# A vision-tower layer on eight cores: three PSUM banks for projections instead of two, three for scores instead of four, and projections emptied one slot later

### Which function is being tuned?

```python
def reference(x, cls_tok, ...):
    h = tok(x)                                  # state-space features: 32 x 256 tokens x 256 channels
    h = concatenate([cls_tok, h], axis=1)       # a class row in front: 257 tokens
    h = h + attn(layernorm(h))
    h = h + ffn(layernorm(h))

def attn(x):                                    # 16 heads of 64
    xn = ln_w * (x - mean) / sqrt(var + 1e-5) + ln_b
    q, k, v = xn @ Wq, split(xn @ Wkv)
    q, k = rmsnorm(q) * q_gamma * 8, rmsnorm(k) * k_gamma * 8      # per head
    return (softmax(q @ k.T) @ v) @ Wo

def ffn(x):                                     # 64 gates of 16 inner units
    s = x @ Win + bin_
    return (einsum(relu(s[..., None] * W1 + b1), W2) + b2) @ Wout + bout
```

### Which lines change?

- Front jobs take banks 3, 5 and 6 in turn; scores take banks 0 to 2. A pair of score products for heads h and h+1 therefore waits until the exponential of head h-2 is done, where it was h-3.
- For images 1 to 3, a front job's product stays in its slot. ScalarE's copies and squares of it come at the start of the next slot, ahead of that slot's attention ("early"). VectorE's remainders and copies come in the next slot, right behind that slot's maxima ("late"). For image 0 both stay where they were.
- The first key jobs, the sums of squares, the two powers on GpSimd and the scaling of keys move one slot later in most places (one power by two slots). The turning of the keys (`kt0` to `kt3`) keeps its slots.
- In the last image the output projection uses banks 1 and 2 and the turned `z` bank 0, with the waits on exponentials that this needs.

```diff
-NEXT_FRONT = [("lc", -4, "act"), ("xt", -4, "dve"), ("k00", -3, "act"), ("k01", -2, "act"), ("qt0", 2, "dve"),
+NEXT_FRONT = [("lc", -4, "act"), ("xt", -4, "dve"), ("k00", -2, "act"), ("k01", -1, "act"), ("qt0", 2, "dve"),
...
-SUM_SLOTS = [(0, 0, 5, 6)] + [(-2, -1, 7, 8)] * (BATCHES - 1) + [()]
-
-RK_SLOTS = [(0, 6)] + [(0, 9)] * (BATCHES - 1)
-RQ_SLOTS = [(2, 10)] + [(5, 12)] * (BATCHES - 1)
-SCALE_SLOTS = [(1, 7)] + [(3, 10)] * (BATCHES - 1)
+SUM_SLOTS = [(0, 0, 5, 6)] + [(0, 1, 8, 9)] * (BATCHES - 1) + [()]
+
+RK_SLOTS = [(0, 6)] + [(2, 10)] * (BATCHES - 1)
+RQ_SLOTS = [(2, 10)] + [(6, 13)] * (BATCHES - 1)
+SCALE_SLOTS = [(1, 7)] + [(4, 11)] * (BATCHES - 1)
...
-               6: ((0, 9), (0, 10)), 7: ((1, -4),), 8: ((1, -3),), 9: ((1, -2), (1, -1), (1, 0), (1, 1))}
+               6: ((0, 9), (0, 10)), 7: ((1, -4),), 8: ((1, -3), (1, -2)), 9: ((1, -1), (1, 0)),
+               10: ((0, 18), (1, 1), (1, 2))}
...
-SCORE_BANKS = 4
+SCORE_BANKS = 3
+FRONT_BANKS = 3, 5, 6
...
-    {"ot0": 6, "ot1": 6, "ot2": 6, "ot3": 6, "pt": 3, "wo": 0, "z2t": 2, "s": 3, "y": 4}]
+    {"ot0": 6, "ot1": 6, "ot2": 6, "ot3": 6, "pt": 3, "wo": 1, "z2t": 0, "s": 3, "y": 4}]
...
+    behind = []
     for b in range(BATCHES):
         for slot in range(HEADS):
+            order += [("early", f, n) for f, n in behind]
             order.append(("attention", b, slot))
+            order += [("late", f, n) for f, n in behind]
+            start = len(order)
...
+            behind = [(f, n) for kind, f, n in order[start:] if kind == "front" and f > 0]
...
-        front = Jobs(FRONT_ORDER, lambda i, b, name: psum[5 + i % 2], s["front_ready"],
+        front = Jobs(FRONT_ORDER, lambda i, b, name: psum[FRONT_BANKS[i % len(FRONT_BANKS)]], s["front_ready"],
...
-            return psum[t][:, 0:DIM] if b.add == BATCHES - 1 else psum[7][:, t * DIM:(t + 1) * DIM]
+            return psum[1 + t][:, 0:DIM] if b.add == BATCHES - 1 else psum[7][:, t * DIM:(t + 1) * DIM]
...
                     if b.add == BATCHES - 1:
-                        wait(pe, s["exp_done"], b, 2 * HEADS, 2 * (HEADS - 2))
+                        wait(pe, s["exp_done"], b, 2 * HEADS, 2 * (HEADS - 1))
...
+                    if b.add == BATCHES - 1:
+                        wait(pe, s["exp_done"], b, 2 * HEADS, 2 * HEADS)
                     keep_clock(bank, SPARE_Z2[b.add])
...
             def front_work(b, slot):
                 if slot == LC_EXP_SLOT and b.add > 0:
                     front_job(b, "lc")
+                if b.add == 0:
+                    empty_banks(b, slot)
+
+            def empty_banks(b, slot):
                 for n in in_slot(FRONTS[b.add], slot):
                     if n in SPLIT or (b.add, n, "act") in FRONT_ORDER and n != "lc":
                         front_job(b, n)
 
-            images(act, attention, front_work, back_work, gates=gates, directions=cls.scalar)
+            images(act, attention, front_work, back_work, gates=gates, directions=cls.scalar, early=empty_banks)
...
+                if b.add == 0:
+                    empty_banks(b, slot)
+
+            def empty_banks(b, slot):
                 for n in in_slot(FRONTS[b.add], slot, "dve"):
                     front_job(b, n)
...
-            images(dve, attention, front_work, back_work, pre_work, gates, class_rows.vector, cls.vector)
+            images(dve, attention, front_work, back_work, pre_work, gates, class_rows.vector, cls.vector,
+                   late=empty_banks)
```

More of the change, by code:

```diff
@@ L1125, in tensor @@
             if slot == 0:
-                for b, name, _ in FRONT_ORDER[-2:]:
+                for b, name, _ in FRONT_ORDER[-3:]:
                     self.front.wait_copied(pe, At(b), name)
@@ L1311, in images @@
         def images(eng, attention, front_work, back_work, pre_work=nothing, gates=nothing, rows=nothing,
-                   directions=nothing):
+                   directions=nothing, early=nothing, late=nothing):
             work = {"attention": attention, "front": front_work, "back": back_work, "pre": pre_work, "gates": gates,
+                    "early": early, "late": late,
                     "rows": lambda b, slot: rows(eng, slot), "class": lambda b, part: directions(eng, part)}
@@ L1631, in back_job @@
                     if b.add == BATCHES - 1 and j == 0:
-                        for f, job, _ in FRONT_ORDER[-2:]:
+                        for f, job, _ in FRONT_ORDER[-3:]:
                             front.wait_copied(pe, At(f), job)
```

### What does the profiler show before the change?

How to read it: one execution, slowest core, us unless ns; L and a number is a source line. 1 busy time by engine, 2 the same in 40 slices (tenths; PEclk the granted TensorE clock), 3 DMA queues, 4 the chain that set the end, 5 groups by cost and what they waited for, 6 DMA issues and landing times.

```text
span 353.2 us, 8278 instructions; the slowest of 8 cores (343.3 to 353.2 us)
## 1 busy us (share of the span) xinstructions
PE 286.2 (81%) x2923; PEld 207.5 (59%) x2923; DVE 265.5 (75%) x806; ACT 242.5 (69%) x618; POOL 201.6 (57%) x178
## 2 busy tenths in 40 slices
PE   2598176889594879988999988889998888999865
PEld 1597164364363457665767656667856677876522
DVE  5799999653873972798788699899767884675685
ACT  4798345042994593898767899796889995378423
POOL 7499991053389386359577739826764853063020
PEclk9999999998996695998999999899999895899978
DMA  6995012550213625141545235323432342165000
GB/s 164 253 338 174 0 70 75 61 39 3 59 32 77 74 60 92 30 91 35 116 62 85 65 87 53 74 61 90 91 92 61 82 97 64 32 121 122 0 30 30
DMA packets 76689, 28.63 MB, mean 81 GB/s; under 512 B 72404, under 2 KB 74712, under 8 KB 76520
## 3 DMA queue, kind: packets, MB, share of 16 engines
q1 hardware_dynamic: 76504, 28.07, 37.0%
q10 hardware_dynamic: 144, 0.03, 0.0%
HBM read 9.21 MB, written 2.10 MB: 32 GB/s over the span
## 4 chain that ended last, share of the span: by engine, by line
PE 33%; DVE 19%; ACT 18%; issue 8%; POOL 7%; DMA 1%; DVEq 0%; ACTq 0%; POOLq 0%; SPq 0%
PE bank L1536 8%; ACT i_e L1687 5%; PE bank L1609 4%; DVE i_scaled L1820 4%; PE bank L1560 3%; DVE i_g L2046 3%; ACT turning L1782 3%; ACT i_kt L1737 2%; PE bank L1497 2%; PE bank L1478 2%; PE bank L1551 2%; POOL i_rk L1410 2%; ACT k_w L1704 1%; PE bank L1639 1%; POOL k_w L1447 1%
## 5 line engine op out<-in xcount | busy, mean ns | idle before, releaser
L1447 POOL TENSOR_TENSOR k_w<-i_e,k_w 128x512 f16<-128x512 f32 x64 | 74.0, 1159 | 77.0 <-ACT k_w L1704 71.9
L1687 ACT ACTIVATE i_e<-bank,i_nb,i_rq 128x256 f32<-128x256 f32 x128 | 71.0, 564 | 10.6 <-DVE i_scaled L1820 10.6
L1820 DVE TENSOR_SCALAR_CACHE_REDUCE i_scaled<-bank,i_nrq,i_nru 128x256 f32<-128x256 f32 x128 | 63.9, 537 | 1.9 <-PE bank L1478 1.9
L1536 PE MATMUL bank<-k_w,i_xnt 128*128 128x512 f16 x192 | 51.2, 408 | 6.5 <-DVE i_xnt L1905 2.3
L1704 ACT ACTIVATE k_w<-i_e 128x512 f16<-128x512 f32 x64 | 40.2, 629 | 1.5
L1497 PEld LDWEIGHTS bank<-i_v,k_w 128*128 128x128 f16 x768 | 31.3, 103 | 15.5 <-issue 12.9
L1497 PE MATMUL bank<-i_v,k_w 128*128 128x64 f16 x768 | 35.8, 200 | 4.8 <-DVE d_w_t L1847 4.3
L1609 PE MATMUL bank<-k_wo,d_w_t 128*128 128x256 f32 x128 | 34.9, 418 | 0.2 <-DVE i_pclst L2003 0.2
L1536 PEld LDWEIGHTS bank<-k_w,i_xnt 128*128 128x128 f16 x192 | 18.3, 104 | 27.5 <-ACT i_ce L1751 4.4
L1478 PE MATMUL bank<-i_kt,i_qt 64*128 64x256 f16 x384 | 28.6, 285 | 0.0
L1410 POOL TENSOR_TENSOR i_rk<-i_ss,k_half 128x16 f32<-128x16 f32 x8 | 23.2, 2902 | 8.7 <-DVE i_ss L1975 8.7
(11 more groups left out here) (279 smaller groups left out, 648.4 us busy)
## 6 DMA issues: line engine op xcount, KB each, us to landing
k_w<-wkv SPq DMA_DIRECT2D x2, 1024.0 KB, 15.4
d_w_t<-wqk_t SPq DMA_DIRECT2D x1, 2048.0 KB, 24.2
k_w<-wq SPq DMA_DIRECT2D x1, 1024.0 KB, 9.8
k_wo<-wo SPq DMA_DIRECT2D x1, 1024.0 KB, 26.8
tokens<-turning SPq DMA_DIRECT2D x4, 256.0 KB, 2.2
k_w<-k_w SPq DMA_TRANSPOSE x64, 2.7
out<-x_all SPq DMA_DIRECT2D x4, 256.0 KB, 2.3
x_all<-tokens SPq DMA_DIRECT2D x16, 48.0 KB
```

Of the source, the lines that this page charges most:

```text
L1447: pool.tensor_tensor(lo, e[h % EXP_BUFS][:, :, :], hi, ALU.subtract).then_inc(s["plo_ready"], 1)
L1536: last = mm(bank[:, :], xnt16[:, i, c, t * P:(t + 1) * P], wt.w16[j][:, c, col:col + 512], start=(n == 0), stop=(n == 5))
L1687: run(e[h % EXP_BUFS][:, t, :], score_bank(b, h)[:, t * SEQ:(t + 1) * SEQ], ACT.Exp, scale=rq[b.parity][:, t, h:h + 1], bias=nb[:, t, h:h ...
L1820: ts(scaled[t][:, :], score_bank(b, h)[:, t * SEQ:(t + 1) * SEQ], nrq[:, t, h:h + 1], nru[:, t, h:h + 1], ALU.mult, ALU.min, accum_out=nb[ ...
```

### What were the times without the change?

| | before |
|---|---|
| measured times | 350.67 and 364.24 us, median 357.45 |
| profiled execution, its own time | 355.02 us |
| span of the slowest core (6) in it | 353.2 us (others 343.3 to 350.7) |
| mean granted TensorE clock, cores | 0.923 (slowest core) to 0.948 |
| TensorE matmul busy | 286.2 us, 81% |
| VectorE busy | 265.5 us, 75% |
| ScalarE busy | 242.5 us, 69% |
| GpSimd busy | 201.6 us, 57% |

### Did it help?

Run time went up by 1.5%.

| | before | after |
|---|---|---|
| median of all runs | 353.67 us (350.67 to 366.96, 10) | 363.56 us (356.02 to 367.22, 11) |
| profiled execution, its own time | 355.02 us | 361.07 us |
| span of the slowest core in it | 353.2 us | 359.3 us (core 3; others 348.4 to 357.1) |
| median span of the cores, die 0 and die 1 | 347.6 and 350.4 us | 352.8 and 353.3 us |

The ratio of after to before is 1.0154, with a 95% interval of 1.0079 to 1.023: the change makes the kernel slower, by about 1.5%. The medians hold executions in which one die ran at a lower clock, more of them after than before; the ratio leaves these out, and the others after lie between 356.0 and 361.1 us.

A forecast was written before the change was run, and what follows sets the result against it. The prediction saw no single bound mid-image: TensorE, then ScalarE, nearly fill 20 us each, tied by a bank cycle. From 352.5 us, -6 us of waits and +3 us for the score bank gave 349.5 us, range 341 to 357 us.

The forecast's parts named there:

- a cycle of product, copy, remainder and free bank: Projections: product fills one of two banks, ScalarE copies, VectorE takes the remainder, only then may TensorE refill it; no size given.
- The change opens this cycle; nearly all of the 6.1 us of waits for a remainder should go.: TensorE, 110 to 300 us: later emptying and a third bank remove nearly all of 3.5 + 2.6 us waiting for remainders.
- The fourth score bank costs about 3 us.: Score products wait for the exponential two heads back: about 0.65 us at one in six of 32 pairs, 3 us.
- 6 us come back.: Whole kernel: the gain term, -6 us, from TensorE's removed waits for remainders between 110 and 300 us.
- Scaling the keys one slot later draws only on slack.: Key scaling: one slot later, priced at nothing, because the keys' turning keeps its slot.
- The way to a slower end that was named: ScalarE-bound stretch: TensorE loses its lead, 32 score waits of about 0.7 us; 16 us more at worst, half near 360 us.

### Why was the prediction wrong?

**The main cause.** The kernel became 1.5% slower (1.0154, 1.0079 to 1.023) because projections were emptied one slot later also at four places where TensorE soon needs the bank or the result (ahead of the first key products of image 1, and in the last slots of images 0, 1 and 2), and it waits there for VectorE's remainders, which now come behind the next slot's maxima. The four intervals between score products at these places grew by 8.7 us against a kernel with all the new banks and slot tables but no later emptying; that kernel took 349.62 us, 0.9921 of the kernel before (0.9876 to 0.9966). With the jobs of four front slots, the token transposes and the six jobs of front slots 5 to 7 (`v01`, `pc`, `kt0`, `k10`, `xb`, `k11`), emptied in their own slot again, and all else as changed, the kernel took 348.46 us, 0.9877 of the kernel before (0.9796 to 0.9957).

**Which bound holds.** The prediction said that engines in program order are tied in a cycle of product, copy, remainder and free bank. That was right, and it is why the result could go either way.

**"The change opens this cycle; nearly all of the 6.1 us of waits for a remainder should go."** This is the step that failed. It counted the waits that the third bank removes and put those that the later emptying makes at nothing. The removed ones did go: the query products' wait of 3.5 us for a value remainder is no longer there, nor is the sums' wait of 2.6 us for a query remainder. But three banks and one slot of delay leave no room where two jobs stand in each slot. In the last two slots of an image stand four jobs. The fourth needs the bank of the first, which VectorE frees in the fourth's own slot, behind that slot's maxima. So TensorE waits for it: 1.54 us at the end of image 1, and the next image's first scores come behind that. (Before, with two banks, it waited 0.71 us for the same remainder one job earlier.) The interval between pairs of scores there is 8.25 us, against 6.22 us in the kernel that has the banks and slot tables but empties in the own slot. The Trainium skill, "PSUM — Partial Sum Buffer", section "Engine vs sequencer instructions", says that ScalarE's and VectorE's queues are strictly first in, first out and that matmuls start and complete in program order. This trace agrees: the key product and the scores behind it stood still for the whole 1.54 us, and the remainder began 1.6 us after its slot's maxima had begun.

**A job that is not only a bank.** The prediction treated late emptying as a matter of banks. The split of the transposed tokens is also the input of the next key product, which in image 0 stands one slot behind. Its wait grew from 1.10 to 4.21 us on the slowest core, with the second key product at the lower clock behind it (2.73 us by 1.46). With the tokens alone split in their own slot the kernel measured 1.0041 of the kernel before (0.9987 to 1.0096); the last three slots of the images make the remaining 1.6 points to 0.9877.

**"The fourth score bank costs about 3 us."** Mis-sized. With three score banks alone the kernel took 352.5 us, 0.9983 of the kernel before (0.9932 to 1.0033). TensorE did wait for exponentials, 2.3 us in its slowest core, but the kernel got no longer by it. In the kernel with all banks and tables they are 6.1 us, and that kernel is faster than the one before.

**"6 us come back."** Also mis-sized. Three front banks with three score banks and nothing later took 350.71 us, 0.9938 of before (0.9896 to 0.998): about 2 us. The waits for these remainders were gone, but waits of 6.3 us for exponentials stood in the kernel's slowest core instead. That the rest of the 6 us was lost where another engine binds, as ScalarE does where it is busy 19.6 us in 20, is likely and not shown.

**"Scaling the keys one slot later draws only on slack."** Right in its cost. With the new slot tables on top of the banks the kernel took 349.62 us, 0.9921 (0.9876 to 0.9966), not to be told from 0.9938 without them. TensorE does wait for scaled keys, 9.3 us in the changed kernel's slowest core where it was 4.6 us before, but the kernel with banks and tables alone has such waits too (8.1 to 9.8 us on its cores) and is faster than the one before.

**The way to a slower end that was named**, lost lead through three score banks, was not the way it went. The outcome was on its side by another road.

**What stays open.** Which engine's lateness matters was tried in one direction: with ScalarE in its own slot and VectorE late the kernel took 372.87 us (1.0566, 1.0457 to 1.0675), so ScalarE's early emptying is not what costs. At the four places TensorE's waits are for VectorE's remainders, which speaks for VectorE's half. The other direction, VectorE in its own slot and ScalarE early in the next, wasn't tried. Two jobs in each slot do not make a wait by themselves: front slots 3 and 4 hold four jobs as well, stayed late in the kernel of 348.46 us, and TensorE has no wait for a query remainder there. What else sets the places that wait apart was not tested. Whether late emptying of the other jobs brings anything is not settled, as 0.9877 and 0.9921 have intervals that overlap.

The Trainium skill, "Perfetto Trace Analysis", section "Matmuls", advises to let independent groups of matmuls rotate through different PSUM banks, so that one is emptied while the next runs. The runs agree with it for the three banks (about 2 us gained), and show a limit: with the emptying one slot later, the same three banks ended in waits of up to 1.54 us at the ends of the images.

### What carries over to other kernels?

Moving the emptying of a bank one slot later needs banks for all products that are made meanwhile: count jobs in the densest two slots, not on average, and look there first for new waits. Leaving the slots that waited in their own slot brought the kernel from 1.0154 to 0.9877 of the kernel before. Look also at what reads the emptied result; if the next product does, its delay is a wait of its own. A wait that vanishes from an engine need not come back as time: of 6 us, a third did here.

### What did the runs show of the hardware?

TensorE's granted clock around the wait for the tokens, in stretches (us, then busy us of each engine, granted clock, DMA share). A granted clock of 1.00 is the upper level, 2.4 GHz, and 0.50 the lower, 1.2 GHz. The first line is the kernel before, the others are the changed kernel:

```profile
109.00:121.00 12.00, 8.60 (x56) 5.46 (x57) 8.18 (x25) 5.97 (x18) 8.80 (x7) 0.50 0.56 78
...
113.00:118.00 5.00, 4.39 (x39) 3.14 (x38) 4.10 (x12) 4.60 (x14) 4.91 (x3) 0.50 0.47 105
118.75:121.50 2.75, 0.00 (x0) 0.00 (x0) 2.68 (x8) 0.58 (x3) 1.15 (x1) 1.00 0.55 125
122.00:128.00 6.00, 5.30 (x24) 2.25 (x24) 3.45 (x12) 2.52 (x7) 0.00 (x0) 0.50 0.05 10
```

In both kernels the clock fell to its lower level near 108 us, in a wait of 4.58 us before and 5.79 us after for scaled keys. Before, it stayed there up to about 121.6 us, through the first key product (2.72 us), and the second took 1.46 us. After, it had come back at about 118.2 us, and fell again at about 121.6 us, within the wait of 4.21 us. Both key products (2.72 and 2.73 us) then ran at the lower level, until about 128.4 us. So a second slow stretch began within the long wait.

With ScalarE copying each projection in its own slot and VectorE late, TensorE was at the upper level when it stopped for 4.51 us; the clock fell at about 208.4 us, as TensorE went on, and the product took 2.72 us instead of 1.46. In the changed kernel a wait of 1.54 us left the clock at its upper level, and the product behind it took 1.47 us. In the kernel of 348.46 us a wait of 2.25 us for the tokens was followed by a product of 2.72 us on one core and of 1.46 us on another.
